# L1 attention in a five-stage audio tower: the softmax division moves from VectorE to GpSimd, the block transpose one step later

## The chip, the cores and the metric

The kernel runs on one core of a Trainium2 chip, as one program for all layers. The metric is the time of one execution on the device in microseconds; a run's time is the median of several executions.

## The reference, cut to what matters

128 samples pass through a tokeniser (two convolutions, a small attention, a third convolution), an attention whose logits are L1 distances, a routed feed-forward, a causal attention and a mixture of experts. The change is in the second of them:

```
v = (x @ wqv_w.T + wqv_b).reshape(b, t, 3 * h, d)        # t = 128 tokens, h = 8 heads, d = 64
q, vf, vb = v[:, :, :h], v[:, :, h:2*h], v[:, :, 2*h:]
k = x[:, :, None, :] * wk[None, None]
a = _l1_scores(q, k)             # -sum_w |q[b,s,h,w] - k[b,t,h,w]| / sqrt(64)
a = concatenate([a, zeros((b, 1, t, h))], axis=1)
a = softmax(a, axis=1)[:, :t]    # over the query tokens s and one extra zero logit
bf = einsum("bsdh,bshw->bdhw", a, vf)
bb = einsum("bdsh,bshw->bdhw", a, vb)
o = (bf + bb).sum(axis=2).reshape(b, t, d)
y = o * sigmoid(1.702 * o)
return x + y @ fanin_w.T + fanin_b
```

## The kernel before, in words

**Tiling.** L1 attention works on 64 pairs of samples (the two samples' 64 features fill the 128 partitions). For a pair the 128 keys are taken one at a time. For a key, one 128x1024 tile (8 heads x 128 queries) holds either relu(q - k), made by VectorE (`tensor_scalar` with subtract and max, L927), or |q - k| / 2, made by ScalarE (L967). TensorE sums each tile over the features with a small window matrix, so that each key's row lands at its place in a PSUM bank (`quad`, L997). As max(q - k, 0) is not yet |q - k|, terms linear in q and k are added later (`add_terms`, L850).

**Steps.** Four keys make a quad; a pair has 32 quads and so 32 steps (`PERIOD`). At each step VectorE makes two of the four tiles, three at eight of the 32 steps (steps 1 and 3 of every eight), and ScalarE the rest. The tiles lie in a ring of four quads (`RING`): neither engine can be more than four quads ahead of TensorE (semaphores `used`). Eight quads fill one PSUM bank of 32 keys (`BANKS` = 4 per pair).

**The order around the change** is written out by hand. Each engine runs `step(at, prev, this, nxt)` for the 32 steps; what is due at a step is looked up in tables and stands ahead of that step's tiles. `BANK_AT` gives the step, for bank 0, of each bank's operations, and bank b comes 8b steps later, running over into the next pair. Before, they are: `terms` at 12, `exp` at 13 (ScalarE, L944, from PSUM to `a`), `total` at 14 (the sum over queries and the extra 1, L857), `inverse` at 15 (L862), `norm` at 16 (L868, the multiply of `a` with the reciprocal, in place, 128x512), `turn` at 17 (L874, 32x32 block transpose of `a` into `aT`). So bank 3's `inverse` falls on step 7 of the next pair, its `norm` on step 8, its `turn` on step 9. `VECTOR_AT` places the rest of VectorE's work: `take_terms` at 5, `take_v` at 7 and 9 (L841, PSUM plus a bias), `gate` at 22, `take_q` at 29, `add_up` at 31 (L884 makes z, L888 adds it into h). Within a step the order is terms, total, inverse, norm, turn, q, take_terms, gate, add_up, v, tiles.

**After the bank.** SyncE's queue spills the divided `a` to DRAM with four DMAs (`spill`, which waits for `norm`), reads it back as `eT`, and writes `aT` to a second DRAM tensor with four DMAs (`regroup`, which waits for `turned`), from which one DMA per pair fetches `aS`. At step 17 of the next pair TensorE's `attend` (L1040, L1044) multiplies `aS` and `eT` with the values. `a`, `den` and `aT` have two slots each, so bank g+2 writes where bank g was.

Steps run straight for the first three pairs and the last two; between them a loop makes two pairs a turn. GpSimd has only four memsets in this stage.

Of the kernel before, what the change touches and what calls it, by code (L numbers as in the profile page):

```python
# [9 lines left out]
ALU = mybir.AluOpType  # L10
# [5 lines left out]
PAIRS = SAMPLES // 2  # L16
# [48 lines left out]
def spread(ap, axis, size):  # L65

    a = ap.unsqueeze(axis)
    shape = list(a.shape)
    shape[axis] = size
    return a.broadcast_to(shape)  # L70


def count(value):

    return max(value, 0) if isinstance(value, int) else value
# [487 lines left out]
BANKS = TOK // BANK_KEYS  # L563
# [11 lines left out]
VECTOR_AT = dict(terms=5, v0=7, v1=9, gate=22, q=29, add=31)  # L575
SCALAR_AT = dict(gate=21)
TENSOR_AT = dict(v=1, terms=1, attend=17, fan=25, q=25)
BANK_AT = dict(terms=12, exp=13, total=14, inverse=15, norm=16, turn=17)


def vector_keys(at):
# [23 lines left out]
def bank_due(stage, at, prev, this):  # L605

    for bank in range(BANKS):
        when = BANK_QUADS * bank + BANK_AT[stage]
        if this and when == at:
            return this, bank  # L610
        if prev and when - PERIOD == at:
            return prev, bank
    return None, None
# [20 lines left out]
def l1_attention(nc, A, h, PS, given, x_dram, half_dram):  # L634
# [8 lines left out]
    with ExitStack() as ctx:  # L643
# [17 lines left out]
        terms = p.sb("terms", [P, 2, TOK])  # L661
        v = p.sb("v", [P, 2, 2 * HEADS * D])
        a = p.sb("a", [P, 2, QUADS, TOK + 4])
        den = p.sb("den", [P, 2, QUADS])
# [8 lines left out]
        s = p.sems("guard folded zeroed warm tile_vector tile_scalar q_psum q terms_psum terms "  # L673
                   "logits exp total inverse norm turned blocks aS spilled eT v_psum wqT_psum wqT bias_prod qsum_psum qsum own_set xprod xterm qterm v o_psum sig yT z_psum z added")
        used = [p.sem(f"quad_used{m}") for m in range(RING)]
        x_in = [p.sem(f"x_in{j}") for j in range(2)]
        T = TOK
# [25 lines left out]
        with nc.Block() as block:  # L703
# [49 lines left out]
            def _(pool):  # L753
# [2 lines left out]
                nc.gpsimd.memset(takes[:], 1.0).then_inc(s.zeroed, 1)  # L756
                nc.gpsimd.memset(a[:], 1.0).then_inc(s.zeroed, 1)

            @block.vector
            def _(dve):  # L760
                dve.wait_ge(given.loaded, 16 * len(given.loads))
# [54 lines left out]
                def take_q(n, j):  # L816
                    dve.wait_ge(s.q_psum, n + 1)
                    nc.vector.tensor_tensor(
                        qs[:, j, :].rearrange("p (h t) -> p h t", h=HEADS),
                        PS[:, 4:6, :].rearrange("p a (h t) -> p (a h) t", t=T), spread(bq[:], 2, T), ALU.add)\  # L820
                            .then_inc(s.q, 1)

                def take_terms(n):
                    dve.wait_ge(s.terms_psum, n + 1)
                    dve.wait_ge(s.qsum, 2)
                    dve.wait_ge(s.logits, 3 * BANKS * n)
                    nc.vector.tensor_scalar(terms[:, 0], PS[:, 3, T:2 * T], qsum_b[:], None, ALU.add).then_inc(s.qterm, 1)
                    dve.wait_ge(s.qterm, n + 1)
                    nc.vector.tensor_scalar(terms[:, 1], terms[:, 0], takes[:, 2:3], None, ALU.mult).then_inc(s.terms, 1)
                    nc.vector.tensor_tensor(xprod[:], PS[:, 3, 2 * T:3 * T].rearrange("p (a k) -> p a k", a=BANKS),  # L830
                                            spread(own_key[:].rearrange("p c k -> p (c k)"), 1, BANKS), ALU.mult)\
                        .then_inc(s.xprod, 1)
                    dve.wait_ge(s.xprod, n + 1)
                    nc.vector.tensor_reduce(xterm[:].rearrange("p a c -> p (a c)"),
                                            xprod[:].rearrange("p a (c k) -> p (a c) k", k=BANK_QUADS), AX.X, ALU.add)\
                        .then_inc(s.xterm, 1)

                def take_v(n, b):
                    dve.wait_ge(s.v_psum, n + 1)
                    dve.wait_ge(s.o_psum, n)  # L840
                    nc.vector.tensor_tensor(v[:, b, :], PS[:, 4 + 2 * b:6 + 2 * b, :].rearrange("p a c -> p (a c)"), bv[:],  # L841
                                            ALU.add).then_inc(s.v, 1)

                def add_terms(n, bank):
                    dve.wait_ge(used[RING - 1], BANK_QUADS * n + 2 * bank + 2)
                    dve.wait_ge(s.terms, n + 1)
                    dve.wait_ge(s.xterm, n + 1)
                    for c in range(3):
                        logits = PS[:, bank % 2, c * T:(c + 1) * T]
                        nc.vector.scalar_tensor_tensor(out=logits, in0=logits, scalar=xterm[:, bank, c:c + 1],  # L850
                                                       in1=terms[:, c // 2], op0=ALU.subtract, op1=ALU.add)\
                            .then_inc(s.logits, 1)

                def total(n, bank):
                    g, slot = BANKS * n + bank, bank % 2
                    dve.wait_ge(s.exp, g + 1)
                    nc.vector.tensor_reduce(den[:, slot, :], a[:, slot, :, 0:T + 1], AX.X, ALU.add).then_inc(s.total, 1)  # L857

                def inverse(n, bank):
                    g, slot = BANKS * n + bank, bank % 2  # L860
                    dve.wait_ge(s.total, g + 1)
                    nc.vector.reciprocal(den[:, slot, :], den[:, slot, :]).then_inc(s.inverse, 1)  # L862

                def normalise(n, bank):
                    g, slot = BANKS * n + bank, bank % 2
                    dve.wait_ge(s.inverse, g + 1)
                    e = a[:, slot, :, 0:T]
                    nc.vector.tensor_tensor(e, e, spread(den[:, slot, :], 2, T), ALU.mult).then_inc(s.norm, 1)  # L868

                def turn(n, bank):  # L870
                    g, slot = BANKS * n + bank, bank % 2
                    dve.wait_ge(s.norm, g + 1)
                    dve.wait_ge(s.blocks, count(16 * QUADS * (g - 1)))
                    nc.vector.transpose(aT[:, slot].rearrange("p a (c k) -> p c a k", c=QUADS),  # L874
                                        a[:, slot, :, 0:T].rearrange("p c (a r) -> p c a r", r=32)).then_inc(s.turned, 1)

                def gate(n):
                    dve.wait_ge(s.sig, n + 1)
                    nc.vector.scalar_tensor_tensor(out=yT[:], in0=sig[:], scalar=1.0, in1=PS[:, 3, 0:T], op0=ALU.add,
                                                   op1=ALU.mult).then_inc(s.yT, 1)  # L880
# [10 lines left out]
                def step(at, prev, this, nxt):  # L891
                    due, bank = bank_due('terms', at, prev, this)
                    if due:
                        add_terms(due[0], bank)
                    due, bank = bank_due('total', at, prev, this)
                    if due:
                        total(due[0], bank)
                    due, bank = bank_due('inverse', at, prev, this)
                    if due:
                        inverse(due[0], bank)  # L900
                    due, bank = bank_due('norm', at, prev, this)
                    if due:
                        normalise(due[0], bank)
                    due, bank = bank_due('turn', at, prev, this)
                    if due:
                        turn(due[0], bank)
                    if nxt and at == VECTOR_AT['q']:
                        take_q(*nxt)
                    if this and at == VECTOR_AT['terms']:
                        take_terms(this[0])  # L910
                    if prev and at == VECTOR_AT['gate']:
                        gate(prev[0])
                    if prev and at == VECTOR_AT['add']:
                        add_up(prev[0])
                    if prev and at == VECTOR_AT['v0']:
                        take_v(prev[0], 0)
                    if prev and at == VECTOR_AT['v1']:
                        take_v(prev[0], 1)
                    if this:
                        n, j = this  # L920
                        m = at % RING
                        if at == 0:
                            dve.wait_ge(x_in[j], x_loads(n, j))
                        dve.wait_ge(used[m], BANK_QUADS * n + at // RING)
                        for c in range(vector_keys(at)):
                            key = key_of(at, c)
                            nc.vector.tensor_scalar(tiles[:, m, c, :], qs[:, j, :], xT[:, j, 0, key:key + 1], 0.0,  # L927
                                                    ALU.subtract, ALU.max).then_inc(s.tile_vector, 1)
# [1133 lines left out]
```

## Time and profile before

| | us |
|---|---|
| median of 3 runs | 5833.84 (5833.56 to 5840.19) |
| the profiled execution | 5834.14, span 5832.1 |
| tokeniser, 0 to about 360 us | PE busy 268.59, DVE 236.70, ACT 146.06, POOL 29.80 |
| L1 attention, about 360 to 4565 us | PE 4101.98, DVE 4068.68, ACT 3898.13, POOL 0.00 |
| routed layers, to about 4735 us | PE 120.51, DVE 96.06, ACT 76.38, POOL 55.80 |
| causal attention, to about 5542 us | PE 702.32, DVE 713.86, ACT 720.06, POOL 32.31 |
| experts, to the end | PE 234.69, DVE 216.00, ACT 130.64, POOL 43.12 |

PE is TensorE's matmuls, DVE VectorE, ACT ScalarE, POOL GpSimd, SPq SyncE's DMA queue. Busy times say how full an engine was, not which one the time hangs on. A matmul's end is modelled, since matmuls are pipelined. In L1 attention the granted clock of TensorE is full (1.00, the 2.4 GHz level). L868, the multiply, has 256 rows of 675 to 695 ns there, together 175.3 us; L874, the transpose, 256 of 695 to 712 ns.

### The profile page before, as it was taken

The numbers are of one execution on the slowest core, as the hardware profiler recorded it, in microseconds if no ns is written. First come the engines' busy times: TensorE is split into PE (matmuls) and PEld (weight loads), VectorE is DVE, ScalarE is ACT, GpSimd is POOL, SyncE is SP. The second block draws the span as 40 slices with busy tenths as digits, with TensorE's granted clock in tenths as the row PEclk, the third lists the DMA queues.
The fourth block names the chain that finished last, engine by engine and source line by source line (L and its number), as shares of the span: only waits on it lengthen the run. The fifth ranks groups of instructions, "written<-read, shape, count | busy, mean of one in ns | idle before, by whom it ended". The sixth has DMA issues, their size and how long they took to land. (4 is left out here: it accounts for less than half of the span.)

```text
span 5832.1 us, 133464 instructions
## 1 busy us (share of the span) xinstructions
PE 5428.1 (93%) x50178; PEld 2225.8 (38%) x50198; DVE 5331.3 (91%) x8937; ACT 4971.3 (85%) x7199; POOL 161.0 (3%) x162
## 2 busy tenths in 40 slices
PE   7969999999999999999999999999999679999878
PEld 3433333333333333333333333333333456666533
DVE  5869999999999999999999999999999669999877
ACT  2559999999999999999999999999999459999844
POOL 0100000000000000000000000000000220000011
PEclk9979999999999999999999999999999889999989
DMA  8812222222222222222222222222222100000000
GB/s 142 150 37 68 75 67 66 67 76 67 68 68 67 75 65 67 66 76 67 68 68 68 75 66 66 66 75 67 67 68 74 55 1 1 0 0 0 1 12 18
DMA packets 402341, 342.67 MB, mean 59 GB/s; under 512 B 64722, under 2 KB 373970, under 8 KB 383954
## 3 DMA queue, kind: packets, MB, share of 16 engines
q1 hardware_dynamic: 401746, 334.44, 22.4%
q8 instruction: 410, 6.72, 0.5%
q14 instruction: 185, 1.52, 0.1%
HBM read 181.14 MB, written 153.11 MB: 57 GB/s over the span
## 5 line engine op out<-in xcount | busy, mean ns | idle before, releaser
L967 ACT ACTIVATE l_tiles<-l_qs,l_nxh 128x1024 f32<-128x1024 f32 x3584 | 3757.7, 1136 | 160.0 <-PE banks L997 137.5
L997 PE MATMUL banks<-l_tiles,l_window 128*32 128x512 f32 x32768 | 3622.6, 594 | 92.6 <-DVE l_tiles L927 49.5
L927 DVE TENSOR_SCALAR l_tiles<-l_qs,l_xT 128x1024 f32<-128x1024 f32 x4608 | 3165.1, 744 | 53.2 <-PE banks L997 53.1
L997 PEld LDWEIGHTS banks<-l_tiles,l_window 128*32 128x32 f32 x32768 | 1016.5, 110 | 2553.7 <-issue 2197.4
L1453 ACT ACTIVATE ca_pr<-ca_sc,ca_nmax 128x128 f32<-128x128 f32 x1024 | 397.3, 398 | 4.7 <-DVE ca_nmax L1423 4.7
L944 ACT ACTIVATE l_a<-banks 128x512 f32<-128x512 f32 x256 | 150.3, 587 | 149.3 <-DVE banks L850 149.3
L850 DVE SCALAR_TENSOR_TENSOR banks<-banks,l_xterm,l_terms 128x128 f32<-128x128 f32 x768 | 222.5, 350 | 3.2 <-PE banks L997 3.2
L868 DVE TENSOR_TENSOR l_a<-l_a,l_den 128x512 f32<-128x512 f32 x256 | 175.3, 685 | 44.7 <-issue 44.7
L1453 ACT ACTIVATION_READ_ACCUMULATOR ca_pr<-ca_sc,ca_nmax 128x1 f32 x1024 | 203.0, 198 | 0.0
L1518 PE MATMUL banks<-caw_ident,ca_pr 128*128 128x128 f32 x1024 | 139.9, 280 | 61.2 <-DVE ca_pr L1404 61.2
L874 DVE STREAM_TRANSPOSE l_aT<-l_a 128x512 f32<-128x512 f32 x256 | 180.1, 703 | 0.1
L857 DVE TENSOR_REDUCE l_den<-l_a 128x4 f32<-128x516 f32 x256 | 174.7, 682 | 0.7 <-ACT l_a L944 0.7
L1404 DVE SCALAR_TENSOR_TENSOR ca_pr<-ca_pr,caw_later,ca_tot 128x1024 f32<-128x1024 f32 x128 | 164.5, 1285 | 4.5
L1423 DVE TENSOR_REDUCE ca_nmax<-ca_sc 128x8 f32<-128x1024 f32 x128 | 156.2, 1220 | 4.4
L1420 DVE TENSOR_TENSOR ca_sc<-banks,caw_mask 128x1024 f32<-128x1024 f32 x128 | 156.0, 1218 | 3.4 <-PE banks L1510 2.6
L1566 PE MATMUL banks<-ca_prT,ca_v 128*64 128x128 f32 x2048 | 138.5, 277 | 20.8 <-ACT ca_prT L1476 20.7
L1533 PE MATMUL banks<-ca_xT,caw_wqk 64*128 64x256 f32 x1024 | 149.8, 412 | 7.1 <-DVE ca_k L1426 3.8
L841 DVE TENSOR_TENSOR l_v<-banks,l1w_bv 128x1024 f32<-128x1024 f32 x128 | 152.1, 1188 | 0.0
L1510 PEld LDWEIGHTS banks<-ca_k,ca_q 64*128 64x128 f32 x2048 | 131.3, 190 | 42.0 <-issue 41.6
L1510 PE MATMUL banks<-ca_k,ca_q 64*128 64x128 f32 x2048 | 143.9, 280 | 0.8 <-issue 0.8
L1518 PEld LDWEIGHTS banks<-caw_ident,ca_pr 128*128 128x128 f32 x1024 | 109.6, 141 | 84.3 <-DVE ca_pr L1404 80.6
L1040 PE MATMUL banks<-l_aS,l_v 128*64 128x128 f32 x2048 | 127.4, 278 | 15.1 <-DMA l_aS<-l_by_query 15.1
(268 smaller groups left out, 4256.5 us busy)
## 6 DMA issues: line engine op xcount, KB each, us to landing
l_bounce<-l_a SPq DMA_DIRECT2D x1024, 64.0 KB, 2.1
l_eT<-l_bounce SPq DMA_DIRECT2D x256, 256.0 KB, 3.2
l_by_query<-l_aT SPq DMA_DIRECT2D x1024, 64.0 KB, 2.5
l_aS<-l_by_query SPq DMA_DIRECT2D x64, 1024.0 KB, 4.8
tok_taps<-tok_bounce SPq DMA_DIRECT2D x96, 128.0 KB, 7.3
tok_xin<-in_x_rows_dram SPq DMA_DIRECT2D x64, 128.0 KB, 4.9
l_xT<-l_x SPq DMA_DIRECT2D x128, 64.0 KB, 4.0
tok_bounce<-tok_h SPq DMA_DIRECT2D x16, 257.0 KB, 3.6
```

What stands on the lines that cost most here:

```text
L850: nc.vector.scalar_tensor_tensor(out=logits, in0=logits, scalar=xterm[:, bank, c:c + 1], in1=terms[:, c // 2], op0=ALU.subtract, op1=ALU.add)\
L857: nc.vector.tensor_reduce(den[:, slot, :], a[:, slot, :, 0:T + 1], AX.X, ALU.add).then_inc(s.total, 1)
L868: nc.vector.tensor_tensor(e, e, spread(den[:, slot, :], 2, T), ALU.mult).then_inc(s.norm, 1)
L874: nc.vector.transpose(aT[:, slot].rearrange("p a (c k) -> p c a k", c=QUADS), a[:, slot, :, 0:T].rearrange("p c (a r) -> p c a r", r=32)). ...
L927: nc.vector.tensor_scalar(tiles[:, m, c, :], qs[:, j, :], xT[:, j, 0, key:key + 1], 0.0, ALU.subtract, ALU.max).then_inc(s.tile_vector, 1)
L967: nc.scalar.activation(tiles[:, m, c, :], qs[:, j, :], ACT.Abs, scale=0.5, bias=nxh[:, j, key:key + 1]).then_inc(s.tile_scalar, 1)
L997: mm = nc.tensor.matmul(PS[32 * c:32 * c + 32, bank % 2, :], window[:, hh, BANK_QUADS - 1 - kq:BANK_QUADS - 1 - kq + 32], tiles[:, m, :, h ...
L1404: nc.vector.scalar_tensor_tensor(out=pr[:, e], in0=pr[:, e], scalar=later[:, 0:1], in1=spread(tot[:, e], 2, TOK), op0=ALU.mult, op1=ALU.mult)\
L1423: nc.vector.tensor_reduce(nmax[:, e], sc[:, e], AX.X, ALU.max, negate=True).then_inc(s.nmax, 1)
L1453: last = nc.scalar.activation(pr[:, e, c, :], sc[:, e, c, :], ACT.Exp, bias=nmax[:, e, c:c + 1], accum_out=tot[:, e, c:c + 1])
L1510: mm = nc.tensor.matmul(PS[:, 2 + a, hp * TOK:(hp + 1) * TOK], q[rows, kslot, hp, kb % 2, kb // 2, :], k[rows, kslot, hp, kb % 2, kb // 2, ...
L1518: mm = nc.tensor.transpose(PS[:, 4 + c // 4, (c % 4) * TOK:(c % 4 + 1) * TOK], pr[:, b % 2, c, :], ident[:])
```

## The change

The multiply `normalise` is issued by GpSimd instead of VectorE, with the same operands and the same wait on `inverse`. GpSimd runs it in a loop of its own over the 64 pairs. `turn` comes at 18 instead of 17, and keeps its wait on `norm`. `total` now also waits for the multiply of two banks before, whose `den` slot it overwrites. `spill` still waits for `norm`.

```
-BANK_AT = dict(terms=12, exp=13, total=14, inverse=15, norm=16, turn=17)
+BANK_AT = dict(terms=12, exp=13, total=14, inverse=15, turn=18)
...
                 nc.gpsimd.memset(a[:], 1.0).then_inc(s.zeroed, 1)
 
+                def normalise(n, bank):
+                    g, slot = BANKS * n + bank, bank % 2
+                    pool.wait_ge(s.inverse, g + 1)
+                    e = a[:, slot, :, 0:T]
+                    nc.gpsimd.tensor_tensor(e, e, spread(den[:, slot, :], 2, T), ALU.mult).then_inc(s.norm, 1)
+
+                with pool.Fori(0, PAIRS) as n:
+                    for bank in range(BANKS):
+                        normalise(n, bank)
...
                 def total(n, bank):
                     g, slot = BANKS * n + bank, bank % 2
                     dve.wait_ge(s.exp, g + 1)
+                    dve.wait_ge(s.norm, count(g - 1))
                     nc.vector.tensor_reduce(den[:, slot, :], a[:, slot, :, 0:T + 1], AX.X, ALU.add).then_inc(s.total, 1)
...
-                def normalise(n, bank):
-                    g, slot = BANKS * n + bank, bank % 2
-                    dve.wait_ge(s.inverse, g + 1)
-                    e = a[:, slot, :, 0:T]
-                    nc.vector.tensor_tensor(e, e, spread(den[:, slot, :], 2, T), ALU.mult).then_inc(s.norm, 1)
...
-                    due, bank = bank_due('norm', at, prev, this)
-                    if due:
-                        normalise(due[0], bank)
```

## Rows read from the trace of the kernel before

**Rows 1.** Stretch 1000 to 4400 us: length, busy PE, PEld, DVE, ACT, POOL, clock, DMA.

```profile
1000.00:4400.00 3400.00, 3323.09 (x32272) 1125.43 (x32266) 3295.60 (x5710) 3162.15 (x3165) 0.00 (x0) 1.00 0.25 69
```

**Rows 2.** Waits, 1000 to 4400 us: who <- for whom: us in total, times, longest.

```profile
DVE l_tiles L927 <- PE banks L997: 43.0, 51, 0.9
DVE l_a L868 <- issue: 39.9, 26, 1.6
DVE h L888 <- DVE l_z L884: 17.9, 52, 0.5
...
ACT l_a L944 <- DVE banks L850: 123.2, 104, 2.0
...
PE banks L997 <- DVE l_tiles L927: 38.9, 63, 1.3
```

**Rows 3.** Timeline of one pair: start, us, engine line, tiles [idle before <- releaser].

```profile
2045.04 1.42 DVE L927 TENSOR_SCALAR l_tiles<-l_qs,l_xT 128x1024 f32<-128x1024 f32 x2 [0.85 <-PE banks L997]
...
2092.34 0.87 DVE L850 SCALAR_TENSOR_TENSOR banks<-banks,l_xterm,l_terms 128x128 f32<-128x128 f32 x3
...
2109.92 1.42 DVE L927 TENSOR_SCALAR l_tiles<-l_qs,l_xT 128x1024 f32<-128x1024 f32 x2 [0.84 <-PE banks L997]
...
2093.39 0.60 ACT L944 ACTIVATE l_a<-banks 128x512 f32<-128x512 f32 x1 [1.94 <-DVE banks L850]
2093.89 14.65 ACT L967 ACTIVATE l_tiles<-l_qs,l_nxh 128x1024 f32<-128x1024 f32 x14
...
2102.43 1.92 PE L997 MATMUL banks<-l_tiles,l_window 128*32 128x512 f32 x16 [0.23 <-ACT l_tiles L967]
2104.28 1.97 PE L1040 MATMUL banks<-l_aS,l_v 128*64 128x128 f32 x32
```

**Rows 4.** Timeline of VectorE behind the reciprocals of banks 1, 2 and 3.

```profile
2048.49 0.17 DVE L862 RECIPROCAL l_den<-l_den 128x4 f32<-128x4 f32 x1
2048.58 1.39 DVE L927 TENSOR_SCALAR l_tiles<-l_qs,l_xT 128x1024 f32<-128x1024 f32 x2
2049.88 0.68 DVE L868 TENSOR_TENSOR l_a<-l_a,l_den 128x512 f32<-128x512 f32 x1
2050.48 0.74 DVE L927 TENSOR_SCALAR l_tiles<-l_qs,l_xT 128x1024 f32<-128x1024 f32 x1
...
2064.27 0.26 DVE L884 SCALAR_TENSOR_TENSOR l_z<-banks,l1w_fan_b 128x128 f32<-128x128 f32 x1
2065.05 0.29 DVE L888 TENSOR_TENSOR h<-h,l_z 128x128 f32 x1 [0.53 <-DVE l_z L884]
...
2080.86 0.17 DVE L862 RECIPROCAL l_den<-l_den 128x4 f32<-128x4 f32 x1
...
2082.06 1.41 DVE L927 TENSOR_SCALAR l_tiles<-l_qs,l_xT 128x1024 f32<-128x1024 f32 x2
```

**Rows 5.** Timeline in the experts stage, and line L1700 alone (ns min/median/max).

```profile
5555.34 2.35 POOL L1686 TENSOR_TENSOR h<-h,ex_ln_xn 128x1024 f32 x1 [1.56 <-DVE ex_ln_xn L94]
...
5555.06 1.21 DVE L1698 TENSOR_REDUCE ex_ln_sum<-h 128x16 f32<-128x1024 f32 x1
5556.30 2.47 DVE L1700 SCALAR_TENSOR_TENSOR ex_ln_xc<-ex_ln_sum,h 128x1024 f32<-128x1024 f32 x1
...
L1700 DVE SCALAR_TENSOR_TENSOR ex_ln_xc<-ex_ln_sum,h x8: 1224/1226/2470, 5546.9 to 5743.0; 128x1024 f32<-128x1024 f32 x8
```

**Rows 6.** GpSimd's instructions by form: busy us, mean ns | idle before.

```profile
L99 POOL TENSOR_TENSOR ca_ln_rstd<-ca_ln_var,ca_ln_minus_half 128x4 f32<-128x4 f32 x32 | 32.2, 1007 | 682.6 <-DVE ca_ln_var L89 682.6
...
L99 POOL TENSOR_TENSOR ex_ln_rstd<-ex_ln_var,ex_ln_minus_half 128x16 f32<-128x16 f32 x8 | 23.3, 2908 | 87.3 <-DVE ex_ln_var L1709 87.3
```

**Rows 7.** Timeline: a GpSimd instruction and the VectorE instruction that released it.

```profile
5591.44 0.17 DVE L1709 TENSOR_SCALAR ex_ln_var<-ex_ln_var 128x16 f32<-128x16 f32 x1
...
5591.70 2.91 POOL L99 TENSOR_TENSOR ex_ln_rstd<-ex_ln_var,ex_ln_minus_half 128x16 f32<-128x16 f32 x1 [12.48 <-DVE ex_ln_var L1709]
```

**Rows 8.** Timeline of SyncE's DMA queue: when aS is issued.

```profile
2091.79 0.34 SPq L740 DMA_DIRECT2D l_aS<-l_by_query  x1
```

## The prediction

> **What bounds the kernel now.** I read the shares of a long stretch first, then who waits for whom in it, then single pairs in order of time. In the stretch of L1 attention no engine is clearly the bound: TensorE is busy 3323.1 of 3400 us (97.7%), VectorE 3295.6 (96.9%), ScalarE 3162.2 (93%), GpSimd not at all, at the full granted clock [rows 1]. So the shares decide nothing; what counts is the chain through one pair. The waits show it. In 3400 us (52 pairs, 65.4 us each) VectorE idles for three reasons only: 43.0 us for a tile buffer (51 times, 0.83 us a pair), 17.9 us for its own z (52 times, 0.34 us a pair) and 39.9 us at the turn of the loop, once in two pairs [rows 2]. Everything else in a VectorE pair is back to back.
>
> The chain of one pair [rows 3]: VectorE is released by TensorE at 2045.04 (step 21: quad 17 has freed its buffer), then works without a pause other than that for z to 2092.34, the "add terms" of step 12 of the next pair. ScalarE's exponential at 2093.39 has waited for that, and 14 abs-tiles follow it without a gap; TensorE waits for the last of them at 2102.43, does attend at 2104.28, then quad 17, and at 2109.92 VectorE is released again. That closes the circle, 64.88 us (a pair with the loop's turn is longer). **So a microsecond of VectorE between step 21 and step 12 of the next pair is a microsecond of the pair; between step 13 and 20 there are 0.83 us of cover.** The per-pair table of waits says the same: TensorE's wait for VectorE's tiles is 38.9 us in 52 pairs, ScalarE's for "add terms" 123.2 us [rows 2].
>
> **What the change saves.** Four multiplies of 128x512 per pair leave VectorE. One costs it 0.60 us from its start to the next start (2049.88 to 2050.48) [rows 4]. Bank 0's stands at step 16, outside the critical stretch; banks 1, 2 and 3 stand at steps 24, 0 and 8, inside. Saved on the chain: 3 x 0.60 = 1.80 us a pair. The waits on VectorE stay as many: one goes with the multiply, `total` gets one on `norm` that is long met (two banks back, about 32 us).
>
> **What it costs.** The multiply runs on GpSimd, for which before has no such row. Nearest: an add of 128x1024 in SBUF, two inputs, 2.35 us [rows 5]; half of that is 1.18, the lower bound. Powers of 128x4 and 128x16 take 1007 and 2908 ns [rows 6]: 158 ns an element, so 0.37 us of fixed cost at most; 0.37 + 512 x (2.35 - 0.37)/1024 = 1.36, the upper bound. I take the middle, S = 1.27 us; nothing in the rows favours an end.
>
> Would it run beside VectorE for free? Rows 5 say no: while GpSimd's add ran (5555.34 to 5557.69), VectorE's one-input reduce of 1.21 us was untouched, but the next instruction, which reads two SBUF inputs, began at 5556.30 and took 2.47 us, where its median is 1.23 [rows 5]. It was held for 1.24 us, the remaining overlap (1.39) less 0.15. The tiles read one tensor, but two take 1.30 us (2048.58 to 2049.88) for 1024 columns each [rows 4], twice the rate of the two-input instruction's 1.23 us. I take it that they fetch the second element a cycle the way that instruction fetches its second input, and are held too. Not held would be the other bound: cost 0.
>
> The Trainium skill says this for tiles outright: a VectorE instruction in a two-port mode and a GpSimd instruction hold one shared port pair exclusively, whoever starts first, and the other blocks (page "SBUF — State Buffer", § Who interferes with whom); fp32 `tensor_scalar` from SBUF to SBUF is such a mode (page "VectorE: DVE Perf Modes", § Mode 2×_2P). This speaks against the change: by it the pair comes out as in the sum below, without it as in rival 2. The trace agrees for the two-input case; for the tiles no row here shows it.
>
> Now bank by bank; t is the reciprocal's start. It takes 0.17, and GpSimd starts 0.09 after the event that releases it (5591.44 + 0.17 to 5591.70) [rows 7], so GpSimd is ready at t + 0.26.
> - Bank 3 (step 7): behind the reciprocal stands `take_v`, one PSUM and one SBUF input, so not held; the first tile is due at t + 1.20 [rows 4]. GpSimd ends at t + 1.53: overlap 0.33, less 0.15 = 0.18 us.
> - Bank 2 (step 31): behind it stand z (0.26) and its wait (mean 0.34), then the two-input add into h, due at 0.09 + 0.26 + 0.34 = t + 0.69 [rows 2, 4]. Overlap 0.84, less 0.15 = 0.69 us.
> - Bank 1 (step 23): tiles stand right behind it. The first is under way when GpSimd comes and ends at t + 0.74; then GpSimd has the port for all of S: 1.27 - 0.15, plus a hand-over of about 0.09 = 1.21 us.
> - Bank 0 (step 15): the same 1.21, less the 0.60 saved: +0.61, under the 0.83 of idle at step 21. Nothing; with that cover gone it would be 0.61.
>
> Sum: 0.18 + 0.69 + 1.21 = 2.08 against 1.80: **+0.28 us a pair.** With S = 1.18: 0.09 + 0.60 + 1.12 = 1.81, so 0.0; with S = 1.36: 0.27 + 0.78 + 1.30 = 2.35, so +0.55.
>
> **The moved transpose** costs the same 0.6 us in either place. For bank 3 it goes from step 9 to 10, behind three tiles and a `take_v`, so the tiles of step 9 come earlier, which takes most of TensorE's wait there; but "add terms" at step 12 is behind both places, and the chain runs through it. So nothing. Its four DMAs on SyncE's queue (`regroup`) stand behind the spill of the same bank. The spill comes sooner (GpSimd is done at t + 1.5, VectorE's multiply began a step, about 2 us, after t), the transpose some 2 us later; aS is issued at 2091.79 and attend starts at 2104.28 [rows 3, 8]: 12 us, so 2 us late costs nothing. GpSimd's queue holds only the multiplies, 16 us apart.
>
> At the end the last pair's bank 3 has no cover: 1.27 + 0.09 against 0.68, +0.7 us once. Sum: 63 x 0.28 + 0.7 = 18 us. The profiled execution took 5834.1 us (span 5832.1), 0.3 above the median: **5852 us.** Bounds of S: 5835 and 5869.
>
> **The rivals.**
> 1. GpSimd does not get in between back-to-back tiles (they overlap: one lasts 0.74, the next starts after 0.65). Then banks 0 and 1 wait for the transpose, the first instruction that is not a tile, and VectorE stands there for 0.09 + 1.27 + 0.09 = 1.45. Bank 1 costs 1.45: +0.52 a pair, 5867; to 5885 with S = 1.36. Bank 0: 0.85 against 0.83. For it: the overlap of the tiles. Against: the page's rule of first come, and nothing in the rows. Chance 0.2.
> 2. **Faster:** tiles are not held, or only by the part of GpSimd's instruction that reads. The place is step 23: bank 1's price falls from 1.21. With no hold at all the chain is 1.80 shorter, capped by TensorE's idle time of 76.9/52 = 1.48 a pair [rows 1]: 93 us, about 5741. With a hold of 0.8 us: 0.74 + 0.22 + 0 = 0.96, so -0.84: 5781. It decides from a hold of 1.18 us down. Against: the 1.24 us of rows 5. Chance 0.08 for none, 0.12 for a short one (5780 to 5822).
> 3. No difference: what VectorE loses at step 23 is absorbed because TensorE still has quads in its ring there, and the chain isn't as tight as I read it: 5834 within 12. For it: the high shares of all three engines. Against: VectorE has no idle time between 21 and 12 in which to catch up. Chance 0.12.
> 4. The multiply takes longer than 1.36 (the divisor is a spread operand): with 1.6, 1.54 + 1.02 + 0.51 = 3.07, and 0.1 at bank 0: +1.4, 5921. Chance 0.08.
>
> **How the numbers follow.** The forecast's case has 0.40 (5835 to 5869), about a third of it within 0.2% (12 us, about what a measurement of this kernel can tell). Faster: 0.08 + 0.12 = 0.20. Same: 0.13 + 0.12 = 0.25. Slower: 0.27 + 0.20 + 0.08 = 0.55. The range leaves out no hold at all and the long multiply: 5800 to 5890.
>
> **What would show it.** Right: 256 rows of a GpSimd multiply near 1.27 us; VectorE without the multiply; single tiles of about 1.9 us behind banks 0 and 1, a long add into h at bank 2, an untouched `take_v`; ScalarE's wait for "add terms" longer than 1.9 us. Wrong: tiles all at 0.74 beside a running GpSimd (rival 2); transposes preceded by idle time (rival 1); a GpSimd row far from 1.27. What I trust least is S: each 0.1 us of it is 0.3 us a pair, 19 us in all.

## The result, and the profile after

The changed kernel takes 5790.55 us (median of 4, 5785.93 to 5791.91) against 5834.5 before: ratio 0.9921, 95% interval 0.9904 to 0.9938. That is 44 us or 0.8% faster, where 5852 (5800 to 5890) and rather slower than faster was forecast. The profiled execution took 5790.51, its span 5788.8. The rest of the kernel varies by some us from execution to execution (VectorE's first tile of L1 attention starts anywhere from 366.5 to 379.6 us in the runs here), so I also give the time from VectorE's first tile of L1 attention to the start of its last, read from the profiled execution: 4178.2 us before (374.0 to 4552.2), 4132.1 after (376.6 to 4508.7), 46 less. Two executions that differ only in what runs ahead of that stage agree in it within 0.2 us (4132.1, and 4131.9 in experiment 4).

The long stretch of L1 attention first (length, busy PE, PEld, DVE, ACT, POOL, clock, DMA), which answers to [rows 1]:

```profile
1000.00:4400.00 3400.00, 3343.62 (x32670) 1146.12 (x32666) 3325.93 (x5572) 3200.58 (x3205) 262.31 (x210) 1.00 0.25 70
```

VectorE has 138 instructions less in it (5572 for 5710) but is busy for longer, 3325.9 us for 3295.6: a held instruction counts as busy, and more than half a pair more fits into the stretch. This share would tell nothing of the gain. The waits do (who waited for whom: us in total, times, longest), against [rows 2]:

```profile
DVE l_tiles L929 <- PE banks L999: 35.4, 57, 0.7
DVE l_tiles L929 <- issue: 26.2, 26, 1.1
DVE h L893 <- DVE l_z L889: 8.5, 53, 0.2
...
ACT l_a L946 <- DVE banks L860: 59.7, 94, 1.2
...
PE banks L999 <- DVE l_tiles L929: 11.6, 9, 1.3
```

TensorE's wait for VectorE's tiles went from 38.9 to 11.6 us, ScalarE's for "add terms" from 123.2 to 59.7: VectorE does come earlier to step 12. The stall at the turn of the loop (26 times) shrank from 39.9 to 26.2 us, and the wait for z from 17.9 to 8.5.

Now single instructions. GpSimd's multiplies of one pair (banks 3, 0, 1, 2), and the line as a group:

```profile
2001.49 1.04 POOL L763 TENSOR_TENSOR l_a<-l_a,l_den 128x512 f32<-128x512 f32 x1 [16.64 <-DVE l_den L873]
2017.71 1.46 POOL L763 TENSOR_TENSOR l_a<-l_a,l_den 128x512 f32<-128x512 f32 x1 [15.18 <-DVE l_den L873]
2033.40 1.46 POOL L763 TENSOR_TENSOR l_a<-l_a,l_den 128x512 f32<-128x512 f32 x1 [14.23 <-DVE l_den L873]
2049.28 1.04 POOL L763 TENSOR_TENSOR l_a<-l_a,l_den 128x512 f32<-128x512 f32 x1 [14.41 <-DVE l_den L873]
...
L763 POOL TENSOR_TENSOR l_a<-l_a,l_den 128x512 f32<-128x512 f32 x256 | 320.7, 1253 | 3842.0 <-DVE l_den L873 3842.0
```

And VectorE behind the reciprocals of banks 3, 1 and 2, which answers to [rows 4]:

```profile
2001.24 0.17 DVE L873 RECIPROCAL l_den<-l_den 128x4 f32<-128x4 f32 x1
2001.32 1.20 DVE L851 TENSOR_TENSOR l_v<-banks,l1w_bv 128x1024 f32<-128x1024 f32 x1
2002.43 2.73 DVE L929 TENSOR_SCALAR l_tiles<-l_qs,l_xT 128x1024 f32<-128x1024 f32 x4
...
2033.15 0.17 DVE L873 RECIPROCAL l_den<-l_den 128x4 f32<-128x4 f32 x1
2033.24 5.49 DVE L929 TENSOR_SCALAR l_tiles<-l_qs,l_xT 128x1024 f32<-128x1024 f32 x7
2038.64 0.70 DVE L879 STREAM_TRANSPOSE l_aT<-l_a 128x512 f32<-128x512 f32 x1
...
2049.12 0.26 DVE L889 SCALAR_TENSOR_TENSOR l_z<-banks,l1w_fan_b 128x128 f32<-128x128 f32 x1
2049.54 0.93 DVE L893 TENSOR_TENSOR h<-h,l_z 128x128 f32 x1 [0.16 <-DVE l_z L889]
```

The mean of 1253 ns is a mixture, and close to the 1.27 forecast only by accident. Alone the multiply takes 1.04; behind banks 0 and 1 its record is 1.46 long because it begins while a tile is under way and waits for it. The tile that is held is recorded as 1.53 us and ends 0.55 after GpSimd's record does. Seven tiles behind bank 1 take 5.49 us where seven take 4.7 unheld (4.69 in the kernel with a tiny multiply, below): held for 0.79. The add into h takes 0.93 for 0.29: held for 0.64. The tiles behind `take_v` start 1.19 after the reciprocal, as before: not held.

### The profile page after: what moved, and what is told of

The parts are those of the page before. It is cut to its first block and busy times, and to the rows that moved or that the text cites. A ratio compares the mean times of both kernels' runs of the same rounds, so it can differ in the third digit from the quotient of the medians.

```text
span 5788.8 us, 134105 instructions
## 1 busy us (share of the span) xinstructions
PE 5408.7 (93%) x50178; PEld 2234.4 (39%) x50198; DVE 5319.9 (92%) x8681; ACT 4972.1 (86%) x7199; POOL 482.0 (8%) x418
## 3 DMA queue, kind: packets, MB, share of 16 engines
q14 instruction: 185, 1.52, 0.1%
## 5 line engine op out<-in xcount | busy, mean ns | idle before, releaser
L929 DVE TENSOR_SCALAR l_tiles<-l_qs,l_xT 128x1024 f32<-128x1024 f32 x4608 | 3250.2, 764 | 73.0 <-PE banks L999 43.3
L763 POOL TENSOR_TENSOR l_a<-l_a,l_den 128x512 f32<-128x512 f32 x256 | 320.7, 1253 | 3842.0 <-DVE l_den L873 3842.0
```

Of the source, the lines that this page charges most:

```text
L763: nc.gpsimd.tensor_tensor(e, e, spread(den[:, slot, :], 2, T), ALU.mult).then_inc(s.norm, 1)
```

## The experiments

Each ran together with the kernel before on the same chip; not all ran on one chip (medians of the kernel before: 5834.5 to 5836.9), so the ratios compare best. Times are medians; in parentheses the 95% interval of the ratio to the kernel before. For the account by step I took from the traces the time from VectorE's first tile of a step to its first tile of the next, averaged over 48 pairs.

**1. The transpose alone, and the multiply alone.** Edits: `turn=18` in the kernel before; `turn=17` in the changed one.

> The kernel before with the block transpose at step 18; the multiply stays on VectorE at step 16. Theory A (the chain of a pair runs through VectorE's add terms at step 12, which stands behind both places of bank 3's transpose): 5834 us, within 6; TensorE's wait for VectorE's tiles falls from 38.9 us in 3400, since step 9 gets its tiles 0.6 us earlier, and ScalarE's wait for add terms stays near 123 us. Theory B (the moved transpose carried a good part of the gain of 44 us): 5800 to 5815.

> The changed kernel with the transpose back at step 17, so only the multiply moves to GpSimd. Theory A: 5790 us, within 6, as the margin of VectorE's tiles at step 9 (0.8 and 1.3 us by pair) is more than the 0.6 of the transpose. Theory B: 5805 or more.

Measured: 5840.77 (1.0001 to 1.0019) and 5784.75 (0.9902 to 0.9929). The whole gain is the multiply's, and theory B falls. In the kernel before, the moved transpose costs: the median is 6 us longer, L1 attention from first to last tile 7.0 us (4185.2 for 4178.2), and ScalarE's wait for add terms rose from 123.2 to 136.1 us. Part of the reason: between step 24's and step 25's first tile VectorE gains 0.53 by the move, where it gains 0.63 at steps 0 and 16; the rest of the 0.12 us a pair is hundredths that I can't place. In the changed kernel the medians differ by 6 us as well, but not because of the transpose: from first to last tile it is 4131.5 with the transpose at 17 and 4132.1 at 18, and most of the difference between the two profiled executions lies ahead of and behind L1 attention.

**2. GpSimd's hold taken away.** The multiply covers one query of 128, so most of the division is left out; instructions and waits stay:

```
-    e = a[:, slot, :, 0:T]
-    nc.gpsimd.tensor_tensor(e, e, spread(den[:, slot, :], 2, T), ALU.mult).then_inc(s.norm, 1)
+    e = a[:, slot, :, 0:1]
+    nc.gpsimd.tensor_tensor(e, e, spread(den[:, slot, :], 2, 1), ALU.mult).then_inc(s.norm, 1)
```

> The changed kernel with GpSimd's multiply cut to one query of 128 (128x4 elements), so most of the division is left out; all instructions and waits stay. It takes GpSimd's hold on VectorE away. Theory A (a running GpSimd multiply holds tiles and two-input instructions): bank 1's 7 tiles go back from 5.49 to about 4.72 us, the add into h from 0.93 to 0.29; the chain is 0.79 shorter at bank 1, and at bank 2 between 0.1 (pair with the loop's turn, whose stall comes back from 1.0 to 1.5) and 0.6; less than 1 us a pair in all, as TensorE has no more to give: 5735 to 5760. Theory C (the tiles are not held; the longer tiles are a matter of the record): 5790, within 6.

Measured: 5760.06 (0.9860 to 0.9890). Tiles are held. Behind bank 0 (first two rows) and bank 1 VectorE now shows this:

```profile
2004.20 4.69 DVE L929 TENSOR_SCALAR l_tiles<-l_qs,l_xT 128x1024 f32<-128x1024 f32 x7
2008.81 0.70 DVE L879 STREAM_TRANSPOSE l_aT<-l_a 128x512 f32<-128x512 f32 x1
...
2019.88 1.39 DVE L929 TENSOR_SCALAR l_tiles<-l_qs,l_xT 128x1024 f32<-128x1024 f32 x2
2021.50 1.42 DVE L929 TENSOR_SCALAR l_tiles<-l_qs,l_xT 128x1024 f32<-128x1024 f32 x2 [0.22 <-PE banks L999]
...
2036.11 0.29 DVE L893 TENSOR_TENSOR h<-h,l_z 128x128 f32 x1 [0.16 <-DVE l_z L889]
```

The last bracket but one was news: freed of 0.79 us at bank 1, VectorE waits 0.22 at step 24 for a tile buffer. And its waits in 3400 us:

```profile
DVE l_tiles L929 <- PE banks L999: 104.2, 157, 1.5
DVE l_tiles L929 <- issue: 43.0, 26, 1.9
DVE h L893 <- DVE l_z L889: 8.5, 53, 0.2
```

Three waits for a buffer a pair. The loop's stall is back at 43.0 us, so its shrinking to 26.2 was the hold at bank 2 running beside it. In the pairs with the loop's turn, taking the hold away therefore gained nothing over the changed kernel (0.01 us); in the others 0.79. The short wait for z stays at 8.5, so that isn't the hold's doing; it goes with the multiply's leaving VectorE's stream (with the multiply there it is 0.53 us in every second pair and 0.16 in the others, without it 0.16 in all). Its cause is open.

**3. The hold alone.** The kernel before, whole; GpSimd gets a buffer of its own:

```
+    pool.wait_ge(s.inverse, g + 1)
+    pool.wait_ge(s.other_done, g)
+    nc.gpsimd.tensor_tensor(other[:], other[:], spread(ones[:], 2, TOK), ALU.mult).then_inc(s.other_done, 1)
```

In the second run `other` is twice as wide.

> The kernel before, whole, and beside it GpSimd multiplies a 128x512 buffer of its own after each reciprocal; nobody waits for it. Theory A: bank 1 costs 0.79, bank 2 0.64 less what the loop's stall and the wait for z absorb (0.54 and 0.37), bank 3 nothing (take_v lies beside it), bank 0 nothing but what goes beyond 0.83 of idle time: 0.9 to 1.1 us a pair, so 5890 to 5905. Theory C: 5834, within 6.

> The kernel before, whole, and beside it a GpSimd multiply of 128x1024 (spread second input) of its own after each reciprocal. With about 1.95 us instead of 1.04 the hold model gives 1.70 at bank 1, 1.55 at bank 2 less 0.45 for the loop's stall and z, 0.85 at bank 3 (take_v covers 1.2 of it) and 1.70 less 0.83 at bank 0: 4.5 us a pair, about 6100. If a hold ends at a fixed time whatever the size: near 5897, the time with 128x512.

Measured: 5897.48 (1.0093 to 1.0124) and 6094.49 (1.0429 to 1.0461), the first inside the range, the second within 6 us of the 6100 forecast. Bank 1's two tiles and bank 2's add beside GpSimd in the first:

```profile
2060.81 2.17 DVE L942 TENSOR_SCALAR l_tiles<-l_qs,l_xT 128x1024 f32<-128x1024 f32 x2
...
2026.23 0.93 DVE L903 TENSOR_TENSOR h<-h,l_z 128x128 f32 x1 [0.16 <-DVE l_z L899]
...
2060.96 1.46 POOL L768 TENSOR_TENSOR l_other<-l_other,l_ones 128x512 f32<-128x512 f32 x1 [15.79 <-DVE l_den L877]
```

By step, the pair grows by 0.79 at 15 and by 0.79 at 23; at 20 it gives 0.79 back, the idle time that covers bank 0. Added work at step 23 counts in full. In the second run the multiply takes 1.90 us and banks 0 and 1 are held for 1.64, bank 3 for 0.76: the hold grows with the multiply. There the total comes out close although its terms don't: in every second pair the loop's stall gave back all of bank 2's 1.49 us (1.52), where 0.45 had been allowed for it and z together, and in the others 0.77 us came up at step 4 that no term foresaw.

**4. The price of GpSimd's forms.** Multiplies at the head of the tokeniser, VectorE standing still; the rest is the changed kernel.

> The changed kernel with twelve GpSimd multiplies on a buffer of its own at the head of the tokeniser, where VectorE stands still: 128x512 with a spread second input, 128x512, 128x1024, 128x1024 spread, 128x256 and 128x4, twice. What was mis-sized is the multiply (1.27 predicted, 1.04 measured). Theory D (the spread second input is cheaper to read than a full one): 128x512 spread 1.04, full 1.18 to 1.27; 128x1024 full 2.35, spread about 1.9. Theory E (the form doesn't matter, the price is not linear in size): 128x512 full 1.04 too. The whole kernel: 5790 to 5815, as the head is waiting for weights anyway.

Measured: 5791.46 in its one run. GpSimd in order: 128x512 with a spread second input, 128x512, 128x1024, 128x1024 spread:

```profile
3.74 1.04 POOL L287 TENSOR_TENSOR tok_probe<-tok_probe 128x512 f32<-128x512 f32 x1
...
4.86 1.26 POOL L287 TENSOR_TENSOR tok_probe<-tok_probe 128x512 f32<-128x512 f32 x1
...
6.20 2.34 POOL L287 TENSOR_TENSOR tok_probe<-tok_probe 128x1024 f32<-128x1024 f32 x1
...
8.61 1.89 POOL L287 TENSOR_TENSOR tok_probe<-tok_probe 128x1024 f32<-128x1024 f32 x1
```

Theory D. With a full second input my estimate of 1.27 was right (1.26). A second input spread over 128 columns is cheaper by 0.22 us at 512 columns; at 1024, spread over 256, by 0.45.

**5. Holds laid beside PSUM instructions.** Reciprocals of banks 0 to 2 at step 20 ahead of `add_terms`, transposes at 22 (not shown: `inverse` now stands first in its step, and VectorE's tiles of step 0 also wait for `q`):

```
+BEHIND_TERMS = dict(inverse=20, turn=22)
...
-        when = BANK_QUADS * bank + BANK_AT[stage]
+        late = bank < BANKS - 1 and stage in BEHIND_TERMS
+        when = BANK_QUADS * bank + (BEHIND_TERMS if late else BANK_AT)[stage]
```

> The changed kernel with the reciprocals of banks 0 to 2 at step 20 instead of 15, in front of the next bank's add terms (three instructions with a PSUM input, 0.78 us, which a running GpSimd multiply does not hold), their transposes at 22; bank 3 as it was. Theory A: bank 1's hold falls from 0.79 to about 0.27, bank 2's (0.64, before the add into h) to 0.27 with the loop's stall back by 0.5: 0.4 to 0.5 us a pair, 5760 to 5772, since 5760 is what the kernel takes with hardly any multiply. Theory C (what counts is not what stands behind the reciprocal): 5790, within 6.

> The same with the transposes one step earlier: 21 for banks 0 to 2, 17 for bank 3. The step of the transpose was worth 6 us in both kernels so far: 5754 to 5766.

Measured: 5808.38 (0.9938 to 0.9966) and 5808.59 (0.9937 to 0.9964): 18 us slower than the changed kernel. The hold did shrink, two tiles behind bank 1's add terms take 1.66 us for 1.41. But:

```profile
2036.18 1.42 DVE L932 TENSOR_SCALAR l_tiles<-l_qs,l_xT 128x1024 f32<-128x1024 f32 x2 [1.78 <-PE banks L1002]
...
2049.31 1.66 DVE L932 TENSOR_SCALAR l_tiles<-l_qs,l_xT 128x1024 f32<-128x1024 f32 x2
```

VectorE now idles 1.78 at step 21: bank 0's transpose had lain before it, in idle time, and was moved behind it, which costs 0.6 a pair. And in every second pair the loop's stall came back by 0.90, with bank 2's hold no longer ahead of it: these pairs grew by 0.86 in all, the others shrank by 0.13. The second version is no faster than the first, against the forecast: the 6 us that it counted on had not been the transpose's in the changed kernel (experiment 1). Next, bank 1 alone (`('inverse', 1): 20, ('turn', 1): 22`).

> The changed kernel with only bank 1's reciprocal put in front of the next add terms (step 28) and its transpose at step 30; the covered version had also moved bank 0's transpose from 18 to 22, into the critical stretch, +0.66 a pair. Here nothing enters it: bank 1's hold falls from 0.79 to 0.25, so 0.5 us a pair, 5758 to 5768. If covering does nothing: 5790.

Measured: 5806.93 (0.9940 to 0.9967). That is slower than the changed kernel too. By step, against the changed kernel: from step 22 to 27 the saved hold and the transpose (-0.09, -0.39, +0.39, -0.62, +0.15, +0.07) leave only -0.5 of the 1.2 us moved away, the rest comes back as waits for a buffer; at steps 28 and 29 stand +0.26 and +0.63. Work taken from steps 23 to 26 is not saved in full; work added at 28 to 30 counts in full.

**6. Bank 3's transpose out of the chain.** One line, in both kernels: `turn` of bank 3 at step 13 of the next pair, then at 12, where it stands right behind add terms.

```
-        when = BANK_QUADS * bank + BANK_AT[stage]
+        when = BANK_QUADS * bank + (20 if (stage, bank) == ('turn', BANKS - 1) else BANK_AT[stage])
```

> The kernel before with one thing moved: bank 3's transpose at step 13 of the next pair instead of 9, behind add terms of step 12. It leaves the critical stretch (steps 21 to 12) for the stretch with 0.83 us of idle time. Theory A (the chain through add terms): the chain is 0.62 shorter, 0.62 x 60 = 37 us: 5798, within 8; VectorE's wait at step 21 falls from 43.0 us in 3400 to about 10, ScalarE's wait for add terms by 30. Rival (VectorE's load counts, not where it lies; or aS now comes too late for attend): 5835 or more.

> The changed kernel with the same move (bank 3's transpose from step 10 to 13). Theory A gives 0.62 again, but the kernel with hardly any multiply took 5760, where TensorE waited for ScalarE's tiles at steps 15 and 16 and VectorE no longer counted: 5758 to 5768. Rival: 5790 or more.

Measured at 13: 5834.95 (0.9990 to 1.0008), and 5788.33 (0.9904 to 0.9931) in the changed kernel: nothing, from first to last tile too (4178.6 for 4178.2 in the kernel before). But the reason stands in the trace (kernel before, moved):

```profile
ACT l_a L944 <- DVE banks L850: 89.6, 104, 1.4
...
PE banks L1040 <- DMA l_aS<-l_by_query: 25.5, 35, 1.3
...
2033.03 1.97 PE L1040 MATMUL banks<-l_aS,l_v 128*64 128x128 f32 x32 [1.16 <-DMA l_aS<-l_by_query]
```

ScalarE's wait for add terms fell by 34 us, as the chain said, but attend then waited for aS, and so VectorE's wait for a buffer stayed at 43.9 us where 10 was forecast. The same with covering bank 1 as well:

> Both moves. The chain would be 1.1 us shorter, but the floor of TensorE and ScalarE holds: 5752 to 5764.

Measured: 5796.33 (0.9919 to 0.9946), short of the forecast again; attend waits 18.7 us for aS here. Then one step sooner:

> The kernel before with bank 3's transpose at step 12, right behind add terms, instead of 9. At step 13 the move took 34 us off ScalarE's wait for add terms, but attend then waited 25.5 us in 3400 for the DMA of aS. At step 12 the transpose comes 1.3 us sooner, which clears most of that wait. Theory A (a microsecond of VectorE ahead of step 12 is one of the pair): 5800 to 5812. Rival (the order of VectorE's work is worth nothing): 5835, within 6.

> The changed kernel with the transposes of banks 0 to 2 at step 17 as before (5785 with all four there) and bank 3's at step 12. 0.6 us a pair would be 36, but TensorE and ScalarE hold the floor at about 5760: 5758 to 5768, the best version so far. Rival: 5785, within 6.

Measured: **5794.11 (0.9918 to 0.9945) and 5754.98 (0.9845 to 0.9875).** In the first, the waits are these:

```profile
DVE l_tiles L927 <- PE banks L997: 13.6, 52, 0.7
ACT l_a L944 <- DVE banks L850: 86.2, 105, 1.4
PE banks L1040 <- DMA l_aS<-l_by_query: 0.4, 1, 0.4
```

40 us for moving one instruction per pair by three steps, in a kernel that does the same work: almost the gain of the whole change. From first to last tile it is 37.3 us (4140.9), and the chain said 37. With the multiply on GpSimd it brings 36.1, against the version with all transposes at 17 (4095.4 for 4131.5): the whole 36, and 3 us below the forecast's range. So the floor of TensorE and ScalarE at 5760, which I had assumed, was not one. VectorE's wait at step 21 fell from 43.0 to 13.6, since the transpose now lies there. With the multiply on GpSimd besides, it is the fastest version, 79.5 us under the kernel before.

**7. Where a saving counts.** One bank's multiply in the kernel before, cut to one query of 128 (most of that bank's division is left out):

```
-    e = a[:, slot, :, 0:T]
+    width = 1 if bank == 1 else T        # 3 in the second kernel
+    e = a[:, slot, :, 0:width]
```

> The kernel before with bank 1's multiply alone cut to one query of 128, on VectorE, so most of that bank's division is left out: about 0.5 us less work at step 24. As predicted at first, all of it would count: 5805. What the kernel with the tiny GpSimd multiply showed (VectorE, 0.6 us earlier at step 24, waits for a tile buffer there): the ring gives back at most 0.3, so 5818 to 5837.

> The same for bank 3's multiply alone (step 8 of the next pair), most of that bank's division left out. Here VectorE is late, no buffer is waited for between step 0 and 12, and the whole 0.5 us counts: 5800 to 5808. If the place makes no difference: the same time as with bank 1's cut.

Measured: 5818.24 (0.9959 to 0.9982) and 5799.51 (0.9929 to 0.9956): 16 and 35 us for the same instruction, 19.0 and 33.6 from first to last tile. By step, bank 1's cut takes 0.29 off the pair, bank 3's 0.53. The first shows where the rest is:

```profile
DVE l_tiles L928 <- PE banks L998: 50.3, 94, 0.9
```

94 waits for a buffer in place of 51.

## Why the prediction was wrong

The sum of VectorE's changes over a pair, in us, predicted and measured (pair with and without the loop's turn; measured from the time between first tiles of neighbouring steps):

| term | predicted | measured |
|---|---|---|
| bank 1: multiply away, tiles held | -0.60 + 1.21 = +0.61 | -0.60 + 0.79 = +0.19 |
| bank 2: multiply away, add into h held | -0.60 + 0.69 = +0.09 | -0.60 + 0.64 = +0.04, then -0.54 (loop's stall) or -0.37 (z) |
| bank 3: multiply away, behind `take_v` | -0.60 + 0.18 = -0.42 | -0.60 |
| sum | +0.28 | -0.91 and -0.74; the whole pair -0.93 and -0.65 |

The mean of -0.79 over some 60 pairs is 47 us; from first to last tile 46 were measured, in the medians 44.

- **The mis-sized term is S**, the multiply on GpSimd: 1.04 us, under the lower bound of 1.18. The bound was half of a 128x1024 add with two full inputs, and I took the spread divisor for no cheaper; if anything I listed it as a danger (rival 4). Experiment 4 shows the form: 1.26 full, 1.04 spread. With S = 1.04 the prediction's own sum is 0 at bank 3, 0.46 at bank 2 and 0.98 at bank 1, 1.44 against 1.80 saved: -0.36 a pair, 5812. So in that sum this term alone turns the sign and makes up 40 of the 61 us between forecast and result. The rest is bank 1, whose hold was S less 0.25 and not S less 0.06 (0.79), and the next point.
- **The second miss: at bank 2 I priced the hold, and not what it lies beside.** It was 0.64 us. That this is near the 0.69 forecast is luck: S was 0.23 too long, and the add came 0.18 sooner than I had it, as the wait for z was 0.16. What I left out is that in every second pair the loop's turn follows a few instructions later, and the hold ran beside its stall at no cost. Experiment 2 shows that (43.0 us of stalls without a hold, 26.2 with). The wait for z, 0.34 a pair in my sum, became 0.16 for another reason, which I have not found.
- **The hold itself was right**: tiles are held as two-input instructions are, the one-input and PSUM forms aren't. Rival 2's cause, a tile not held at all, is refuted (experiments 2 and 3), though the time falls in its span for a short hold: it priced 0.8 us at 5781. Its other form, a hold for only a part of GpSimd's instruction, has nothing for it either: the held tile ends 0.55 us behind GpSimd's record, whether that is 1.46 us long or 2.31 (experiment 3). What was short was the instruction. The sign turned at S = 1.18, as the prediction said; S went past it. The Trainium skill says that whoever issues first gets the shared port pair for the whole instruction, and the other blocks (page "SBUF — State Buffer", § Who interferes with whom). The trace agrees: GpSimd got in between two back-to-back tiles, 0.4 us of waiting in its record of 1.46. So rival 1 fell as well: no transpose waited.
- The Trainium skill gives GpSimd about 2.6 cycles an element for two inputs, at 1.2 GHz (page "GPSIMD Engine Reference", § 3.1 Elementwise — side-by-side cycle accounting). An estimate from that is 1.11 us for 512, without any fixed part. The rows here give (2.34 - 1.26)/512 = 2.1 ns an element for full inputs, 2.5 such cycles, and (1.89 - 1.04)/512 = 1.7 ns for a spread one.
- **The chain held at its end, and not where I had it start.** Step 12 as the end was right: 40 us for a transpose moved behind it (experiment 6), 35 for bank 3's cut (experiment 7). That "a microsecond of VectorE between step 21 and step 12 is a microsecond of the pair" was right only for an added one. A saved one at step 24 is worth about half (0.29 of 0.53), because VectorE runs up to the ring's limit there. In the changed kernel nothing was saved at bank 1, so this cost the forecast nothing.
- The cover at bank 0 was right: +0.19 at step 15, -0.19 at step 20.
- The transpose "costs nothing" was right for the changed kernel (0.6 us from first to last tile) and off by 7 in the kernel before. That aS had 12 us of room was too generous: from its issue to its landing the DMA takes 4.8 us (the median before), so some 7.5 were left. At step 13, some 8 us after its old place, attend waited.
- Rival 3 (everything absorbed) and rival 4 (a long multiply) did not occur.

## What to carry to other kernels

When instructions move to an engine that shares a port with their old one, what counts is what stands behind them in the old engine's stream: put them ahead of instructions that read PSUM or one input at plain rate, or ahead of a stall that comes anyway. But count what has to move with them: in experiment 5 the hold shrank as forecast, and the kernel became 16 to 18 us slower than the changed one, as a transpose moved too. Find the instruction on which the others wait (here add terms at step 12) and take everything movable from in front of it before making anything faster: three steps for a transpose brought 40 us, a new engine for the multiply 44. And price an instruction from a row of its own form; a spread operand is another form.

## What the runs showed of the hardware

- A GpSimd multiply that meets a running VectorE tile waits for that tile only, and holds the next: 1.46 us recorded for 1.04, two tiles 2.17 for 1.39.
- GpSimd's two-input multiply of 512 columns takes 1.26 us, with a second input spread over 128 columns 1.04; for 1024 columns 2.34, and 1.89 spread over 256.
- VectorE's stall at the loop's turn runs beside a hold just ahead of it and shrinks by as much: 1.65 us without a hold, 1.01 behind one of 0.64, and 0.3 us in all of 3400 behind holds of 1.49.
